# A decoder block on one core: the first stage in another order, normalisation as scale and shift on ScalarE

**Trace summary.** One profiled execution on the slowest core, in us unless ns is written; L12 is line 12 of the kernel. 1 busy time (PEld: TensorE's weight loads), 2 busy tenths in 40 slices (PEclk: granted clock), 3 DMA queues, 4 the chain that ended last, 5 costly groups with the idle time before them and its releaser, 6 DMA issues. The chain is left out here.

```text
span 729.0 us, 11789 instructions
## 1 busy us (share of the span) xinstructions
PE 703.2 (96%) x3624; PEld 582.4 (80%) x3624; DVE 502.2 (69%) x1303; ACT 301.1 (41%) x901; POOL 350.5 (48%) x298
## 2 busy tenths in 40 slices
PE   6799999999999999999999999999999999989997
PEld 5577888888888888888888888888888887766674
DVE  5877766666666566667656656666666667999865
ACT  4553234443534342534343434344434436735431
POOL 1688634353546243536453426465343333656532
PEclk9899999999999999999999999999999999999999
DMA  8522111111111010111110001121000006000011
GB/s 298 177 86 88 31 43 29 31 43 31 45 45 43 30 29 29 43 29 44 48 53 15 29 29 43 29 72 43 30 29 16 1 1 197 1 1 1 0 58 58
DMA packets 19630, 35.50 MB, mean 49 GB/s; under 512 B 2635, under 2 KB 3659, under 8 KB 19587
## 3 DMA queue, kind: packets, MB, share of 16 engines
q1 hardware_dynamic: 19587, 35.01, 15.7%
HBM read 32.91 MB, written 2.10 MB: 48 GB/s over the span
## 5 line engine op out<-in xcount | busy, mean ns | idle before, releaser
L1238 POOL TENSOR_TENSOR pr<-pr,rc 128x512 f32<-128x512 f32 x64 | 66.6, 1041 | 294.7 <-DVE rc L1061 294.7
L733 ACT CAST pT_h<-ps 128x512 fp32r<-128x512 f32 x64 | 37.6, 587 | 242.1 <-PE ps L520 242.1
L1002 DVE TENSOR_TENSOR pT_l<-ps,pT_h 128x512 fp32r<-128x512 f32 x64 | 44.2, 691 | 101.5 <-ACT pT_h L733 101.5
L257 PE MATMUL ps<-wo_h,o_h 128*128 128x512 f32 x256 | 105.9, 413 | 2.7 <-DVE o_l L1025 2.5
L1209 POOL TENSOR_TENSOR qr<-qr,rot 128x512 f32<-128x512 f32 x80 | 102.4, 1288 | 10.0 <-DVE rot L951 9.8
L771 ACT ACTIVATE pr<-pr,nmx 128x128 f32<-128x128 f32 x256 | 99.8, 394 | 13.0 <-DVE nmx L1042 13.0
L257 PE MATMUL ps<-xT_h,wq_h 128*128 128x512 f32 x256 | 104.1, 407 | 0.8 <-DVE rot L951 0.7
L259 PE MATMUL ps<-wo_h,o_l 128*128 128x512 f32 x256 | 100.8, 394 | 0.0
L259 PE MATMUL ps<-xT_h,wq_l 128*128 128x512 f32 x256 | 100.2, 391 | 0.0
L258 PE MATMUL ps<-wo_l,o_h 128*128 128x512 f32 x256 | 100.1, 391 | 0.0
L258 PE MATMUL ps<-xT_l,wq_h 128*128 128x512 f32 x256 | 99.7, 389 | 0.0
(11 more groups left out here) (156 smaller groups left out, 1516.6 us busy)
## 6 DMA issues: line engine op xcount, KB each, us to landing
stg<-in_stream SPq DMA_DIRECT2D x96, 256.0 KB, 2.6
xres<-in_x SPq DMA_DIRECT2D x8, 256.0 KB, 6.9
out<-ost SPq DMA_DIRECT2D x8, 256.0 KB, 2.1
spm<-in_spmask SPq DMA_DIRECT2D x1, 1024.0 KB, 8.1
g_raw<-in_w1q SPq DMA_DIRECT2D x1, 688.0 KB, 4.0
g_raw<-in_w3q SPq DMA_DIRECT2D x1, 688.0 KB, 6.9
bg_raw<-in_bg_rows SPq DMA_DIRECT2D x1, 516.0 KB, 8.5
bu_raw<-in_bu_rows SPq DMA_DIRECT2D x1, 516.0 KB, 10.3
```

The lines of the kernel that those rows point to most:

```text
L257: pe.matmul(dst, a_hi, b_hi, start=first, stop=False)
L1002: dve.tensor_tensor(pT_l[:], ps[:, 4, :], f(pT_h[:]), ALU.subtract).then_inc(pT_lod, 1)
L1238: pool.tensor_tensor(pr[:, n % 2], pr[:, n % 2], rc[:, n % 2, :].rearrange("p (h a) -> p h a", a=1) .to_broadcast([P, HG, P]), ALU.mult).t ...
```

**Timings so far.**

| | before |
|---|---|
| median of three runs | 731.62 us |
| the profiled execution's own time | 731.16 us |
| its span in the profile | 729.0 us |
| TensorE busy | 703.2 us, 96% |
| VectorE busy | 502.2 us, 69% |
| ScalarE busy | 301.1 us, 41% |
| GpSimd busy | 350.5 us, 48% |

**Computes.**

```python
attn = einsum("ds,td->st", w1, w2) * sparse_mask
x = x + gelu(einsum("bds,st->bdt", layernorm(x), attn) + b2)
x = x + cross_attention(layernorm(x), ctx)   # 32 query heads, 8 key/value heads of 128, rotary positions, then wo
x = x + qlora_ffn(layernorm(x))              # silu(gate) * up, then down

def _layernorm(x, eps=1e-05):
    m = jnp.mean(x, axis=-1, keepdims=True)
    v = jnp.var(x, axis=-1, keepdims=True)
    return (x - m) / jnp.sqrt(v + eps)
```

**Modification.** What it does, piece by piece: the first two normalisations become `rstd*x + shift` on ScalarE (`Identity`, with a 128x1 `shift` made on VectorE) instead of a two-scalar operation on VectorE. TensorE transposes the first two batches before the last quarter of the weight product, and mixes batches 0 and 1 together, one contraction block at a time. VectorE alternates mask products and low-part subtractions. Statistics of batches 4 to 7 come one batch a step, each with its own power on GpSimd. The context is streamed first half first, the chunks are spread over the steps by a list, and both key tiles are projected first, at steps 4 and 6.

```diff
-        early_tiles = {B - 1: [0], B: [1, 2], B + 1: [3, 4], B + 2: [5, 6]}
-        PRE = 4
+        early_tiles = {4: [0], 6: [1], 7: [2], 8: [3], 9: [4, 5], 10: [6]}
+        chunks_by = [CH_A, CH_A + 2, CH_A + 4, CH_A + 6, CH_A + 9, CH_A + 11, CH_A + 12, CH_A + 14, CH_A + 15, CH_A + 17,
+                     CH0 + CH_EVEN, CH0 + CH_EVEN]
...
+        early_order = [(0, 0), (1, 0)] + [(0, e) for e in range(1, TE)] + [(1, e) for e in range(1, TE)]
...
# TensorE
+            for k in range(KC - 1):
+                weight_product(k)
             pe.wait_ge(in_cst, 16)
             transpose_a(1, 0)
             transpose_a(1, 1)
+            weight_product(KC - 1)
+            for k in range(KC):
+                pe.wait_ge(at_lod, k + 1)
+                for b in range(2):
+                    if k == 0:
+                        pe.wait_ge(tr_lo, place_a[1, b] + 1)
+                    mix(b, k)
+                if k == 1:
+                    transpose_a(1, 2)
+                if k == 3:
+                    transpose_a(1, 3)
...
-                    pe.wait_ge(rope_add, at(TE * (n // 4) + TE, TPT, turn))
+                    pe.wait_ge(rope_add, at(TE * (n // 4) + TE, TPT, turn) if n >= FIRST else TE + 1)
...
# ScalarE
+            def norm_a(norm, b):
+                i = place_a[norm, b]
+                act.wait_ge(shifted, place_h[norm, b] + 1)
+                if i >= 2:
+                    act.wait_ge(tr, i - 1)
+                act.activation(xn[:, i % 2, :], xres[:, b, :], ACT.Identity,
+                               bias=shift[:, norm - 1, b:b + 1], scale=rstd[:, norm - 1, b:b + 1]).then_inc(xnd, 1)
...
+            norm_a(1, 0)
+            norm_a(1, 1)
+            load_table(ACT.Gelu)
...
             split_a(1, 0)
             split_a(1, 1)
+            norm_a(1, 2)
+            split_at(0)
+            norm_a(1, 3)
+            split_at(1)
+            split_at(2)
+            split_at(3)
+            split_a(1, 2)
+            for c in early_chunks(0):
                 chunk(c)
...
# VectorE
+            def shift_a(norm, b):
+                dve.wait_ge(powd, powers(norm - 1, b))
+                dve.scalar_tensor_tensor(out=shift[:, norm - 1, b:b + 1], in0=mv[:, norm - 1, b, 0:1], scalar=-1.0,
+                                         in1=rstd[:, norm - 1, b:b + 1], op0=ALU.mult, op1=ALU.mult)\
+                   .then_inc(shifted, 1)
...
+            split_a(1, 0)
+            shift_a(1, 2)
+            shift_a(1, 3)
+            split_a(1, 1)
             dve.wait_ge(in_spm, 16)
+            mask_product(0)
+            mask_product(1)
+            split_at(0)
+            mask_product(2)
+            split_at(1)
+            mask_product(3)
+            split_at(2)
+            split_at(3)
...
# GpSimd
+            for b in range(1, B + LAG):
+                if b + 3 < B:
+                    inverse_a(0, b + 3)
+                if b <= B:
+                    pool.wait_ge(gel, b)
+                    pool.tensor_tensor(xres[:, b - 1, :], xres[:, b - 1, :], yb[:, (b - 1) % 2, :], ALU.add)\
                         .then_inc(x1d, 1)
+                    inverse_a(1, b - 1)
+                for t in early_tiles.get(b - 1, []):
+                    add_rope(t, None)
                 for c in early_chunks(b):
                     chunk(c)
```

More of the change, by code:

```diff
@@ L105, in decoder_block @@
         rstd = sb(ctx, "rstd", [P, 3, B])
+        shift = sb(ctx, "shift", [P, 2, B])
         nmx = sb(ctx, "nmx", [P, 2, HG])
@@ L228, in decoder_block @@
         bns = sem("bns")
-        wprod, attd, at_hid, at_lod = sem("wprod"), sem("attd"), sem("at_hid"), sem("at_lod")
+        wprod, attd, at_hid = sem("wprod"), sem("attd"), sem("at_hid")
+        at_lod, shifted = sem("at_lod"), sem("shifted")
         tr, tr_hi, tr_lo = sem("tr"), sem("tr_hi"), sem("tr_lo")
@@ L274, in chunk_dst @@
             if c < CH0:
-                k, hf = (c - CH_A) // 2, (c - CH_A) % 2
+                hf, k = divmod(c - CH_A, KC)
                 cols = slice(hf * HALF, (hf + 1) * HALF)
@@ L310, in decoder_block, with powers, tile_of @@
         place_a = {t: i for i, t in enumerate(turns_a)}
-        early_tiles = {B - 1: [0], B: [1, 2], B + 1: [3, 4], B + 2: [5, 6]}
-        PRE = 4
+        early_tiles = {4: [0], 6: [1], 7: [2], 8: [3], 9: [4, 5], 10: [6]}
+        chunks_by = [CH_A, CH_A + 2, CH_A + 4, CH_A + 6, CH_A + 9, CH_A + 11, CH_A + 12, CH_A + 14, CH_A + 15, CH_A + 17,
+                     CH0 + CH_EVEN, CH0 + CH_EVEN]
         def early_chunks(b):
-            rest, steps = CH0 + CH_EVEN - CH_A - PRE, B + LAG - 1
-            return range(CH_A + PRE + rest * min(b, steps) // steps,
-                         CH_A + PRE + rest * min(b + 1, steps) // steps)
+            return range(chunks_by[b], chunks_by[b + 1])
+        turns_s = [(0, 0), (0, 1), (0, 2), (0, 3)]
+        for b in range(1, B + 1):
+            turns_s += [(0, b + 3)] * (b + 3 < B) + [(1, b - 1)]
+        place_s = {t: i for i, t in enumerate(turns_s)}
+        POWS = len(turns_s) - 2
+        turns_h = [(1, 0), (1, 1), (1, 2), (1, 3)]
+        for b in range(1, B + 2):
+            turns_h += [(2, b - 2)] * (b >= 2) + [(1, b + 3)] * (b + 3 < B)
+        place_h = {t: i for i, t in enumerate(turns_h)}
+        def powers(norm, b):
+            i = place_s[norm, b]
+            return i // 2 + 1 if i < 4 else i - 1
+        early_order = [(0, 0), (1, 0)] + [(0, e) for e in range(1, TE)] + [(1, e) for e in range(1, TE)]
+        def tile_of(t):
+            return early_order[t] if t < 2 * TE else (t // TE, t % TE)
         UPS = FT * 4
@@ L370, in load_chunk, with load_ctx @@
                   .then_inc(in_stg[c % RING], 16)
+            def load_ctx(c):
+                hf, k = divmod(c - CH_A, KC)
+                load_chunk(c, src=stream[CH_A + 2 * k + hf])
             for c in range(RING):
@@ L382, in _ @@
             sp.dma_start(spm[:], spmask.rearrange("(m p) t -> p m t", p=P)).then_inc(in_spm, 16)
-            for b in range(4, B):
+            for b in range(4, 6):
                 sp.dma_start(xres[:, b, :], x[b]).then_inc(in_x[b], 16)
+            for c in range(CH_A, CH_A + RING):
+                load_ctx(c)
+            for b in range(6, B):
+                sp.dma_start(xres[:, b, :], x[b]).then_inc(in_x[b], 16)
+            for c in range(CH_A + RING, CH0):
+                load_ctx(c)
             sp.dma_start(maskq[:], mask.rearrange("b q k -> q b k")).then_inc(in_mask, 16)
-            for c in range(CH_A, 4 * RING):
-                load_chunk(c)
             with sp.Fori(0, (NCH - 4 * RING) // RING) as turn:
@@ L418, in _, with weight_product @@
         def _(pe):
-            for k in range(KC):
+            def weight_product(k):
                 pe.wait_ge(chunk_hi, 2 * k + 2)
@@ L440, in project @@
             def project(t, turn):
-                half, e = t // TE, t % TE
+                half, e = tile_of(t)
                 g = half // 2
@@ L458, in project, with mix, mix_bias @@
                 mm.then_inc(tile_mm, 1)
+            def mix(b, k):
+                cols = slice(b * S, (b + 1) * S)
+                three(pe, ps[:, 6 + b % 2, :], xT_h[:, k, cols], xT_l[:, k, cols],
+                      at_h[:, k, :], at_l[:, k, :], k == 0, False)
+            def mix_bias(b):
+                pe.matmul(ps[:, 6 + b % 2, :], ones[:], b2_s[:], start=False, stop=True).then_inc(ymm, 1)
+            for k in range(KC - 1):
+                weight_product(k)
             pe.wait_ge(in_cst, 16)
@@ L462, in _ @@
             transpose_a(1, 1)
-            for b in range(B + LAG):
-                if 0 < b and b + 2 < B:
+            weight_product(KC - 1)
[9 more added lines that the diff above has]
+                    transpose_a(1, 3)
+            pe.wait_ge(b2_lo, 1)
+            mix_bias(0)
+            mix_bias(1)
+            for b in range(2, B + LAG):
+                if b + 2 < B:
                     transpose_a(1, b + 2)
@@ L471, in _ @@
                     pe.wait_ge(tr_lo, place_a[1, b] + 1)
-                    if b >= 2:
-                        pe.wait_ge(gel, b - 1)
-                    cols = slice(b * S, (b + 1) * S)
+                    pe.wait_ge(gel, b - 1)
                     for k in range(KC):
[L476 to L485, removed]
+                        mix(b, k)
+                    mix_bias(b)
                 for t in early_tiles.get(b, []):
@@ L702, in split_a, with split_at, gelu @@
                          ps[:, 4 + i % 2, :].rearrange("p (k t) -> p k t", k=KC)).then_inc(tr_hi, 1)
+            def split_at(m):
+                act.wait_ge(attd, m + 1)
+                act.copy(at_h[:, m, :], atf[:, m, :]).then_inc(at_hid, 1)
+            def gelu(b):
+                act.wait_ge(ymm, b + 1)
+                if b >= 2:
+                    act.wait_ge(x1d, b - 1)
+                act.activation(yb[:, b % 2, :], ps[:, 6 + b % 2, :], ACT.Gelu).then_inc(gel, 1)
+            norm_a(1, 0)
+            norm_a(1, 1)
```

(86 more changed lines are left out.)

**Forecast.** The start of slot 0 sets the end, and GpSimd's 52 us of first-stage work limits it to about 76 to 78 us. Taking 4.6 us off in all, it predicted 727.0 us, from 723.5 to 730.8 us.

**Effect.** Run time went up by 0.67%.

The changed kernel takes 734.99 us (median of 7 runs, 734.18 to 736.43) against 729.74 us for the kernel before (median of 7 runs, 728.80 to 732.04): ratio 1.0067, 95% interval 1.0049 to 1.0086. It is slower by 5.2 us; the forecast was 727.0 us, in a range up to 730.8 us.

The account below looks back on a forecast made before the run.

Parts of the forecast that it names:

- The end follows the start of slot 0: Whole kernel: TensorE has hardly a gap from slot 0 (82.12 us), so the gain is how much earlier slot 0 starts.
- The first mix starts 1.5 us earlier, the third 5 to 6 us earlier, or 2.5 us if the clock falls: Passage from weight product to mix on TensorE: first mix 1.5 us earlier; third at about 29 us if clock stays up.
- GpSimd, started at about 25 us, has 52 us of work and ends at 77 us: First stage: GpSimd's chunks, additions (45 us) and powers (7 us) limit slot 0 to about 76 to 78 us.
- 4 us of gaps in the rest could go: Third mix to slot 0, 47.55 us: some 43 us of matmuls on TensorE, so 4 us could go.
- The way to a slower time: Step 4: TensorE waits for GpSimd's nine chunks, ScalarE's normalisations delay them; slot 0 about 85 us, 734.5 us; slower chance 0.07.

Follow-up runs that it names:

- the late keys: The changed kernel with its seven early projections back in the order and at the steps (7 to 10) of the kernel before: 738.26 us, ratio 1.0107.

**Why the prediction was wrong.**

**The outcome and its cause.** The changed kernel is slower by 5.2 us (734.99 against 729.74 us), all of it between the first residual addition and the first attention slot: in the profiled executions that stretch takes 56.31 us instead of 50.83 us. The main cause is GpSimd's order inside a step together with a VectorE operation that did not run beside GpSimd's. The change puts the power of the second normalisation right behind the residual addition whose statistics it needs; before, the power behind an addition belonged to the batch before. So GpSimd stands for about 1.21 us in each of eight steps, 10.2 us in all against 0.4 us before. And the 128x1 shift, with two tensor inputs, is held beside GpSimd's work (a median of 1.1 us in that stretch, 0.15 us where it was free), and holds the normalisation on ScalarE and the transposes on TensorE back. With both undone (the power behind the chunks of the step, ScalarE's chunk casts ahead of its normalisations, the shift with one tensor input) and all other parts of the change kept, the kernel took 730.99 us, a ratio of 1.0004 (0.9992 to 1.0017) to the kernel before. Neither of the two alone gives it all back: with the power and the casts moved it took 733.25 us and the shift was held up to 2.96 us; with the other form of shift alone 735.39 us, and GpSimd still waited 9.7 us. The casts were moved with the power and not by themselves. GpSimd's waits for casts in the stretch were 1.3 us in the changed kernel, against the 10.2 us for statistics, but how the two moves share the 1.7 us that they gave back together is open.

**"The end follows the start of slot 0": right.** Slot 0 starts 5.4 us later and the span is 4.7 us longer.

**"The first mix starts 1.5 us earlier, the third 5 to 6 us earlier, or 2.5 us if the clock falls": only the first half.** The first mix came 1.0 us earlier (21.75 instead of 22.77 us), the clock fell all the same, and the two first batches were done near 30.7 us. But the third mix began at 34.14 us, only 0.4 us earlier, since TensorE then waited 2.72 us to transpose the fifth batch's tile. The forecast had followed TensorE from one mix to the next and not asked who would make the next tile: its power stood behind two chunks on GpSimd, and its shift was held beside GpSimd's addition.

**"GpSimd, started at about 25 us, has 52 us of work and ends at 77 us": the step that failed.** The work was rather overrated: 3.0 us from the first chunk to the first addition and 44.7 us from there to slot 0, some 48 us. What the sum left out are the waits: from that addition to slot 0 GpSimd did nothing for 11.6 us, 10.2 us of them for the statistics. The forecast took an engine that is full in one window of 4 us to stay full, and added up durations, though the diff moved a power directly behind the addition that its input depends on. Even before the change GpSimd had been free for 8.4 us of the 50.83 us (50.83 less 42.43 us busy). GpSimd also began its chunks at 28.02 us, not 25, because ScalarE's first casts stand behind a wait for transposes; that by itself was not the cause, for with the casts moved ahead GpSimd started at 24.39 us and the kernel took 735.68 us.

**"4 us of gaps in the rest could go": the other way.** The sum behind it does not come out: the 209 TensorE instructions between the third mix and slot 0 take 39.8 us at 21 in 4 us, not 43 us, and TensorE had been idle there for only 2.1 us (47.55 less 45.49 us busy). After the change its idle time between the first addition and slot 0 rose from 3.0 to 7.4 us (56.31 less 48.89 us busy), and stretches at the lower clock followed the gaps: 13 matmuls in 4 us from 48 to 52 us at a mean of 0.71, against 1.00 throughout before. No run shows the gain that was forecast either: without GpSimd's waits and the held shift the kernel only comes back to where it was.

**The way to a slower time was named, with nearly the right price and, in the main, the wrong gate; that its price came so near was luck.** It gave 734.5 us, by a wait of TensorE for the key tile of step 4 and by ScalarE's normalisations in front of the chunk casts. TensorE began the first key tile at 52.05 us straight behind the mix, without a wait, and GpSimd's waits for casts were the 1.3 us above. With the projections put back to the later steps the kernel took 738.26 us, so the early keys help; with the normalisations put back on VectorE it took 736.64 us, so taking them off ScalarE alone wins nothing. A slower time deserved more than a chance of 0.07: by the forecast's own reading GpSimd was full, and then every wait that the diff adds to its chain makes the stage longer.

**The held shift.** The Trainium skill, page "SBUF — State Buffer", section "Who interferes with whom", states that a VectorE instruction with two SBUF inputs contends with a GpSimd instruction that reads SBUF, and that the one that comes second is blocked fully. The trace agrees: beside a GpSimd addition that had started 0.06 us before, the shift with two tensor inputs took 1.22 us and ended with the addition, and the shift with one took 0.20 us.

**What to carry to other kernels.**

When an in-order engine has most of a stage's work, add up its waits with its work: for each instruction moved, ask which engine makes its input, and whether that engine can have begun before the instruction in front has ended. An instruction whose input comes back over another engine belongs one piece of independent work later, not directly behind its cause. A tiny operation on the way to a long one is worth its form: with two tensor inputs on VectorE it was held here by the additions and subtractions that GpSimd had under way, with one it was not.

**What the runs showed of the hardware.**

- The shift of 128x1 on VectorE took 0.15 to 0.16 us when it was free, about 1.2 us when it was held through one GpSimd addition, and 2.96 us when GpSimd went from an addition straight into two chunk subtractions (48.17 to 51.13 us; GpSimd ended at 51.11 us): here the waiting VectorE operation did not get in between. The same arithmetic with one tensor input and a per-partition scalar took 0.20 us beside the same GpSimd operation.
- TensorE's clock was at its lower level in stretches that came after gaps of TensorE of 1.9 to 2.7 us in the changed kernel's profile: behind the gap of 2.72 us a matmul came every 0.43 us instead of 0.23 us. But executions differ. After the gap ahead of the first mix, 2.31 us, the clock fell in the changed kernel's profile (0.70 from 24 to 28 us). With a gap of 2.09 us at the same place it fell in the profile of the late keys (0.65 from 24 to 28 us) and stayed at 1.00 in that of the power, the casts and the shift changed together.
